# Block order, chain staggering and the last norms in a graph-layer kernel

## The edit

The small block (32 rows) is now k = 32, the first of each chain, and all later ones are full; a zero row stands in front of adj_t. Chains 0 and 1 go in step, one block ahead of chains 2 and 3. Products follow their count by one pair instead of two at the end (the last 10 pairs). Sums of chains 0 and 1 are saved by VectorE instead of ScalarE. The last norms work in place in x1b, with a buffer of squares per chain and four sets of small buffers; the squares of chains 2 and 3 are ScalarE's, those of 0 and 1 GpSimd's; the root and the reciprocal become one ScalarE function, whose first use is 40 tiles before the end, and the order of the last steps on VectorE and TensorE is new.

```diff
@@ -34,7 +34,6 @@
 
 
 BLK = P - 1
-FIRST_BLK = N - BLK * (N // BLK)
 NB = N // BLK + 1
 PAIRS = GROUPS // 2
 RING = 16
@@ -43,8 +42,7 @@
 SC = 4
 
 
-STEPS = NB + PAIRS - 1
-PAIR_ORDER = [(NB - 1 - (s - m), m) for s in range(STEPS) for m in reversed(range(PAIRS)) if 0 <= s - m < NB]
+PAIR_ORDER = [(NB - 1 - s + m // 2, m) for s in range(NB + 1) for m in range(PAIRS) if 0 <= s - m // 2 < NB]
 PAIR_AT = {pair: j for j, pair in enumerate(PAIR_ORDER)}
 ORDER = [(k, 2 * m + 1 - h) for k, m in PAIR_ORDER for h in range(2)]
 AT = {tile: n for n, tile in enumerate(ORDER)}
@@ -55,7 +53,7 @@
 
 def lag(j):
 
-    return 3 if j < 119 else 2
+    return 3 if j < len(PAIR_ORDER) - 10 else 1
 
 
 def used_by(j):
@@ -65,7 +63,8 @@
 
 def block_rows(k):
 
-    return (0, 1, FIRST_BLK) if k == 0 else (FIRST_BLK + BLK * (k - 1) - 1, 0, P)
+
+    return (BLK * k, 0, P) if k < NB - 1 else (BLK * k + 1, 1, N - BLK * k)
 
 
 
@@ -149,7 +146,7 @@
         sums = sb("sums", [P, TILES, UNITS], fp32)
         small = sb("small", [P, 4, TILES], fp32)
         share = sb("share", [P, TILES, UNITS], fp32)
-        ln = sb("ln", [P, 3, 5, QB], fp32)
+        ln = sb("ln", [P, 1 + PAIRS, 5, QB], fp32)
 
         acc = [es.enter_context(nc.psum_tensor(f"acc{i}", [P, ZC], fp32)) for i in range(BANKS)]
         zb = [es.enter_context(nc.psum_tensor(f"zb{i}", [P, QC], fp32)) for i in range(2)]
@@ -239,13 +237,12 @@
         def sums_of(m):
             return acc[UNITS - 1 - m]
 
-        def last_rows(m):
-
-            return (scores[:, i, 0:QB * D].rearrange("p (t d) -> p t d", d=D) for i in (m % 2, 2 + m % 2))
+        def last_squares(m):
+            return scores[:, m, 0:QB * D].rearrange("p (t d) -> p t d", d=D)
 
         def last_sums(m):
 
-            return scores[:, m % 2, QB * D:2 * QB * D]
+            return scores[:, m, QB * D:2 * QB * D]
 
         def last_products(m):
 
@@ -256,7 +253,7 @@
 
         def ln_of(n):
 
-            return ln[:, 0 if n < BATCHES else 1 + n % 2, :, :]
+            return ln[:, 0 if n < BATCHES else 1 + n - BATCHES, :, :]
 
         block = es.enter_context(nc.Block())
 
@@ -417,20 +414,18 @@
                 split_x1(m)
 
             def last_square(m):
-                y, square = last_rows(m)
+                y = x1b[:, pair_rows(m), :]
                 pool.wait_ge(last_sum, m + 1)
-                nc.gpsimd.tensor_tensor(square, y, y, ALU.mult).then_inc(last_squared, 1)
+                nc.gpsimd.tensor_tensor(last_squares(m), y, y, ALU.mult).then_inc(last_squared[m], 1)
 
             def last_multiply(m):
-                y, _ = last_rows(m)
+                y = x1b[:, pair_rows(m), :]
                 pool.wait_ge(last_inv, m + 1)
-                nc.gpsimd.tensor_tensor(x1b[:, pair_rows(m), :], y, ln_of(BATCHES + m)[:, 2, :].unsqueeze(2).broadcast_to([P, QB, D]),
-                                        ALU.mult).then_inc(out_ready[m], 1)
+                nc.gpsimd.tensor_tensor(y, y, ln_of(BATCHES + m)[:, 2, :].unsqueeze(2).broadcast_to([P, QB, D]), ALU.mult).then_inc(out_ready[m], 1)
 
             last_square(0)
             last_square(1)
             last_multiply(0)
-            last_square(2)
             last_multiply(1)
             last_multiply(2)
 
@@ -475,13 +470,16 @@
 
             def save_sums(m):
                 act.wait_ge(w_used, PAIR_AT[0, m] + 1)
-                if m >= 2:
-                    act.wait_ge(sums_multiplied, m - 1)
-                nc.scalar.activation(last_sums(m), sums_of(m)[:, :], ACT.Copy).then_inc(sums_saved, 1)
+                nc.scalar.activation(last_sums(m), sums_of(m)[:, :], ACT.Copy).then_inc(sums_saved[m], 1)
+
+            def last_square(m):
+                y = x1b[:, pair_rows(m), :]
+                act.wait_ge(last_sum, m + 1)
+                nc.scalar.activation(last_squares(m), y, ACT.Square).then_inc(last_squared[m], 1)
 
             def last_roots(m):
                 act.wait_ge(last_var, m + 1)
-                nc.scalar.activation(ln_of(BATCHES + m)[:, 2, :], ln_of(BATCHES + m)[:, 1, :], ACT.Sqrt).then_inc(last_root, 1)
+                nc.scalar.activation(ln_of(BATCHES + m)[:, 2, :], ln_of(BATCHES + m)[:, 1, :], ACT.Abs_reciprocal_sqrt).then_inc(last_root, 1)
 
             def row_read(n):
 
@@ -499,19 +497,15 @@
                 nc.scalar.activation(weights[:, n % RING, :], vb[n % 3], ACT.Relu, bias=floor[:, first:first + 1]).then_inc(w_made, 1)
                 if n == 3:
                     share_exp(1)
-                for m in range(2):
-                    if n == 2 * TAKE_AT[m] + 1:
-                        save_sums(m)
-                if n == TOTAL - 3:
-
-                    nc.scalar.activation(ln[:, 0, 4, :], power[:, :], ACT.Sqrt, scale=-1.0)
+                if n == TOTAL - 40:
+
+                    nc.scalar.activation(ln[:, 0, 4, :], power[:, :], ACT.Abs_reciprocal_sqrt, scale=-1.0)
             save_sums(2)
+            save_sums(3)
             last_roots(0)
-            save_sums(3)
+            last_square(2)
             last_roots(1)
-            y, square = last_rows(3)
-            act.wait_ge(last_sum, 4)
-            nc.scalar.activation(square, y, ACT.Square).then_inc(last_squared, 1)
+            last_square(3)
             last_roots(2)
             last_roots(3)
 
@@ -672,32 +666,30 @@
                                         below[:, 0:1], None, ALU.mult).then_inc(parts_saved, 1)
                 yield
 
+            def save_sums(m):
+                dve.wait_ge(w_used, PAIR_AT[0, m] + 1)
+                nc.vector.tensor_copy(last_sums(m), sums_of(m)[:, :]).then_inc(sums_saved[m], 1)
+
             def last_a(m):
-                y, _ = last_rows(m)
+                y = x1b[:, pair_rows(m), :].rearrange("p (h t) d -> p h t d", h=2)
                 dve.wait_ge(sums_multiplied, m + 1)
                 dve.wait_ge(x1b_ready, 2 * m + 2)
-                if m >= 2:
-                    dve.wait_ge(out_ready[m - 2], 1)
-                nc.vector.tensor_tensor(y.rearrange("p (h t) d -> p h t d", h=2), last_products(m),
-                                        x1b[:, pair_rows(m), :].rearrange("p (h t) d -> p h t d", h=2), ALU.add).then_inc(last_sum, 1)
+                nc.vector.tensor_tensor(y, last_products(m), y, ALU.add).then_inc(last_sum, 1)
 
             def last_b(m):
-                _, square = last_rows(m)
-                dve.wait_ge(last_squared, m + 1)
-                for _ in paced(variance(square, BATCHES + m, slice(0, QB), last_var)):
+                dve.wait_ge(last_squared[m], 1)
+                for _ in paced(variance(last_squares(m), BATCHES + m, slice(0, QB), last_var)):
                     pass
 
             def last_c(m):
-                y, _ = last_rows(m)
-                at, n = slice(0, QB), BATCHES + m
                 dve.wait_ge(last_root, m + 1)
-                link(nc.vector.reciprocal(ln_of(n)[:, 2, at], ln_of(n)[:, 2, at]))
-                for _ in paced(polish(n, at, last_inv)):
+                for _ in paced(polish(BATCHES + m, slice(0, QB), last_inv)):
                     pass
-                if m == PAIRS - 1:
-                    dve.wait_ge(last_inv, m + 1)
-                    nc.vector.tensor_tensor(x1b[:, pair_rows(m), :], y, ln_of(n)[:, 2, :].unsqueeze(2).broadcast_to([P, QB, D]),
-                                            ALU.mult).then_inc(out_ready[m], 1)
+
+            def last_multiply(m):
+                y = x1b[:, pair_rows(m), :]
+                dve.wait_ge(last_inv, m + 1)
+                nc.vector.tensor_tensor(y, y, ln_of(BATCHES + m)[:, 2, :].unsqueeze(2).broadcast_to([P, QB, D]), ALU.mult).then_inc(out_ready[m], 1)
 
             for g in range(GROUPS - 2):
                 for q in reversed(range(UNITS)):
@@ -736,21 +728,26 @@
                 for _ in range(2):
                     while jobs and next(jobs[0], jobs) is jobs:
                         jobs.pop(0)
+                if j == PAIR_AT[0, 0] + 1:
+                    save_sums(0)
+                if j == PAIR_AT[0, 1] + 1:
+                    save_sums(1)
             for job in jobs:
                 for _ in job:
                     pass
             last_a(0)
+            last_a(1)
             last_b(0)
-            last_a(1)
+            last_b(1)
             last_c(0)
-            last_b(1)
             last_a(2)
             last_c(1)
+            last_a(3)
             last_b(2)
-            last_a(3)
+            last_b(3)
             last_c(2)
-            last_b(3)
             last_c(3)
+            last_multiply(3)
 
         @block.tensor
         def _(pe):
@@ -859,8 +856,8 @@
                 blocks = fills(m)[i]
                 for j, k in enumerate(blocks):
                     row, at, _ = block_rows(k)
-                    tile, down = divmod(row - at, P) if k else (0, -1)
-                    for part in range(1 + (down > 0)):
+                    tile, down = divmod(row - at - 1, P) if k else (0, -1)
```

(17 more changed lines are left out.)

## The computation

```python
def _layernorm(x, axis=-1, eps=1e-05):
    m = jnp.mean(x, axis=axis, keepdims=True)
    v = jnp.var(x, axis=axis, keepdims=True)
    return (x - m) / jnp.sqrt(v + eps)

# x [4096, 64], adj [4096, 4096] of 0 and 1 (density 0.000488), N = 4096, d = 64
def L0(x, r, A, ...):
    aggregated = (x @ W_obj + b_obj) + A.T @ (x @ W_nobj + b_nobj) + (r @ W_rel + b_rel)
    scores = (x @ Wa_w[:d] + (r @ Wa_w[d:]).T + Wa_b) * A
    attention = jax.nn.softmax(scores, axis=1)
    return x @ W_skip + b_skip + jnp.einsum('ij,ik->ik', attention, aggregated)

def L1(x, adj, weight, bias):
    support = x @ weight
    mask = (adj != 0)
    rank = jnp.cumsum(mask, axis=1)
    deg = rank[:, -1:]
    k = jnp.minimum(deg, 100.0)
    pos = rank - (deg - k)
    w = mask * jnp.where(pos > 0, 0.5 ** (k - pos), 0.0)
    return w @ support + bias

x = _layernorm(x + L0(x, ...))
x = _layernorm(x + L1(x, adj, weight, bias))
```

## Baseline

| what | us |
|---|---|
| median of 3 runs | 375.09 |
| profiled execution: its time, its span | 375.58, 373.8 |
| TensorE matmuls busy | 334.4 (89%) |
| ScalarE busy | 324.2 (87%) |
| VectorE busy | 292.0 (78%) |
| GpSimd busy | 140.4 (38%) |
| mean transfer rate over the span | 372 GB/s (139.02 MB) |

### Its profile

One profiled execution on the slowest core, in us unless ns is written; L12 is line 12 of the kernel. 1 busy time (PEld: TensorE's weight loads), 2 busy tenths in 40 slices (PEclk: granted clock), 3 DMA queues, 4 the chain that ended last, 5 costly groups with the idle time before them and its releaser, 6 DMA issues.

```text
span 373.8 us, 12457 instructions
## 1 busy us (share of the span) xinstructions
PE 334.4 (89%) x4936; PEld 218.4 (58%) x4936; DVE 292.0 (78%) x544; ACT 324.2 (87%) x554; POOL 140.4 (38%) x295
## 2 busy tenths in 40 slices
PE   3998989999989899998859999999999999999970
PEld 3976767677767676766634544444445555555440
DVE  3777989899989899998975788777767676665475
ACT  1668888999898989897897999999999999999861
POOL 5715558511111111111780474647372907000042
PEclk9999999999999999999998999999999999999995
DMA  7999899999999999999999999999999999999213
GB/s 272 416 408 407 302 364 369 412 408 408 406 409 405 408 405 408 408 407 409 407 406 409 409 407 408 409 406 408 408 409 408 405 410 407 407 408 323 78 30 84
DMA packets 40745, 139.02 MB, mean 372 GB/s; under 512 B 6896, under 2 KB 7280, under 8 KB 40688
## 3 DMA queue, kind: packets, MB, share of 16 engines
q1 hardware_dynamic: 40400, 138.00, 94.1%
q10 hardware_dynamic: 288, 0.23, 0.2%
HBM read 137.17 MB, written 1.05 MB: 370 GB/s over the span
## 4 chain that ended last, share of the span: by engine, by line
PE 68%; DMA 15%; DVE 7%; issue 6%; ACT 4%; SPq 0%; DVEq 0%; ACTq 0%
PE acc L817 22%; PE acc L851 15%; PE zb L807 14%; PE zb L835 12%; DMA ahead<-in_adj_t 9%; DMA area_a<-in_adj_t 4%; PE zb L777 4%; DVE scores L601 2%; ACT scores L461 2%; ACT area_z L499 1%; DMA ahead<-in_xr_t 1%; PE zb L867 1%; PE acc L764 1%; DVE ahead L725 1%; DVE ln L634 1%
## 5 line engine op out<-in xcount | busy, mean ns | idle before, releaser
L499 ACT ACTIVATE area_z<-zb,floor 128x512 uint16<-128x512 f32 x264 | 158.2, 715 | 6.4 <-PE zb L835 5.8
L461 ACT ACTIVATE scores<-scores,negmax 128x1024 f32<-128x1024 f32 x128 | 146.4, 1145 | 17.6 <-POOL negmax L362 13.7
L601 DVE CUSTOM_DVE_ANT_0 scores<-area_a,zb 128x1024 f32<-128x1024 f32 x120 | 140.0, 1217 | 11.8 <-PE zb L807 9.0
L817 PEld LDWEIGHTS acc<-parts,area_a 128*128 128x128 bf16 x2880 | 101.4, 98 | 41.0 <-issue 13.0
L817 PE MATMUL acc<-parts,area_a 128*128 128x64 bf16 x2880 | 107.1, 193 | 10.9 <-issue 10.6
L851 PE MATMUL acc<-area_z,parts 128*64 128x512 bf16 x792 | 109.4, 380 | 0.2 <-ACT area_z L499 0.2
L807 PE MATMUL zb<-area_z 128*128 128x512 bf16 x256 | 76.5, 380 | 2.4 <-DVE top L601 1.7
L725 DVE COPY ahead<-area_z 1x1024 uint16<-1x1024 uint16 x64 | 48.9, 769 | 28.1 <-ACT area_z L499 16.3
L725 DVE COPY area_a<-area_z 1x1024 uint16<-1x1024 uint16 x64 | 50.3, 787 | 22.3 <-DMA area_a<-in_adj_t 13.5
L851 PEld LDWEIGHTS acc<-area_z,parts 128*64 128x64 bf16 x792 | 48.7, 109 | 30.3 <-ACT area_z L499 2.4
L362 POOL TENSOR_SCALAR negmax<-top 128x1 f32<-128x1 f32 x116 | 24.2, 209 | 109.1 <-DVE top L601 109.1
(11 more groups left out here) (96 smaller groups left out, 226.2 us busy)
## 6 DMA issues: line engine op xcount, KB each, us to landing
area_a<-in_adj SPq DMA_DIRECT2D x30, 2048.0 KB, 12.6
ahead<-in_adj_t SPq DMA_DIRECT2D x64, 512.0 KB, 15.7
area_a<-in_adj_t SPq DMA_DIRECT2D x64, 512.0 KB, 15.6
ahead<-in_adj SPq DMA_DIRECT2D x2, 2048.0 KB, 15.6
ahead<-in_xr_t SPq DMA_DIRECT2D x4, 512.0 KB, 7.5
out<-rows_kept SPq DMA_DIRECT2D x4, 256.0 KB, 2.6
ahead<-in_adj_t SPq DMA_DIRECT2D x4, 128.0 KB, 15.6
vecs<-in_vecs ACTq DMA_DIRECT2D x1, 161.0 KB, 2.7
```

Source lines behind the costliest of these rows:

```text
L461: nc.scalar.activation(scores[:, n % SC, :], scores[:, n % SC, :], ACT.Exp, bias=negmax[:, g * GT + t, q:q + 1], accum_out=sums[:, g * GT ...
L499: nc.scalar.activation(weights[:, n % RING, :], vb[n % 3], ACT.Relu, bias=floor[:, first:first + 1]).then_inc(w_made, 1)
L601: nc.vector.tensor_tensor_reduce(out=scores[:, n % SC, :], in0=unit_area(g, q)[:, t, :], in1=zb[n % 2][:, :], scale=1.0, scalar=-3.0e38, o ...
L817: last = mm(acc[q][:, b * D:(b + 1) * D], upper(unit_area(g, q)[:, t, b * P:(b + 1) * P]), parts[:, row + 1, k * D:(k + 1) * D], start=g = ...
```

## Expected

The adj_t transfers were taken to pace the counting stage: last full panel at 346.3, weights ending at 350.3, then norms of 10.2 and 3.0 to the end give a span of 363.5, median 364.9 us, range 362.4 to 369.5.

## On the chip

The edit saved 0.72% of the run time.

The changed kernel takes 371.84 us (median of 5, 370.52 to 373.36) against 375.09 us (5 runs, 373.24 to 375.54): a ratio of 0.9928, 95% interval 0.9902 to 0.9954, so 3.3 us by the medians where 10.2 were forecast. The gain is clear of the noise but under 2%. The profiled execution took 371.84 us with a span of 369.9.

What follows compares the result with a forecast made beforehand.

Steps and rivals of the forecast that it cites:

- work moves from behind the last full landing to where a backlog is worked off: Counting stage: small block first, where some 4 us of backlog is worked off; two pairs left behind the last block but one.
- the 1.11 that was read from a count of 18 tiles in 10 us: Counting stage: ScalarE makes weights at 1.11 us a pair, against 1.28 us for a 512 KB panel's transfer.
- the rival by which it never does: Counting stage: ScalarE, held near 1.28 us a pair, never works off the backlog; about 376 us, slower given 0.04.
- the last full panel landing at 346.3 us: End of the adj_t transfers: 1.84 MB from 341.25 at full rate takes 4.5 us, so landing at about 346.3.
- allowed 0.5 us for engines that lag: End of the adj_t transfers: an allowance for lagging engines, added to the bytes over the full rate.
- the forecast saving of 9 us in the weights: End of the counting stage: weights end at 350.3 in place of 359.2, 9 us less.
- a small panel brings almost no transfer time: Counting stage: the four 128 KB panels cost ScalarE and TensorE as much as full ones but almost no transfer time.
- From the last landing to the last weights: End of counting: row copy 0.74, count some 0.6, two weight tiles 0.6 each, about 1.3 more: 346.3 to 350.3.
- The norms: Behind the last weights: 11.5 us shrinks to 10.2 as reciprocals, the table load (1.28) and two saves (0.6 each) leave.
- The rest to the end of the span: Behind the norms' last multiply: 3.0 us to the end of the span, as before.
- 350.3 were forecast for the weights: Counting stage: the last weights end at 350.3 us in place of 359.2.
- 363.5: Whole kernel: forecast span of the profiled execution, some 10.3 less than 373.8.

## Afterwards

### Why the prediction had the direction and missed the size

The kernel was forecast at 364.9 us (range 362.4 to 369.5), 10.2 faster, and took 371.84, 3.3 faster.

- **The main cause of the gain is the place of the small block.** With it alone put back to the end the changed kernel took 373.86 us (0.9978 of the kernel before, 0.9956 to 0.9999), and the change without the new order of the chains, but with the small block first, 371.43 us (0.9909, 0.9887 to 0.9931); the whole change has 0.9928 (0.9902 to 0.9954). So the place is worth 0.5 to 0.7% (1.9 to 2.6 us). With the small block last and the old order, so that only the saves, the shorter lag of the products, the table load and the norms were new, it took 373.88 us, about 0.2% less than the kernel before (0.9958 to 0.9998); and the order gave nothing that was measured. It was forecast that work moves from behind the last full landing to where a backlog is worked off, and this holds: from the end of the transfers to the end of the weights it was 8.6 us before and is 5.05 after, 7.3 with the small block alone put back, and ScalarE's first wait came at 312 instead of 292 us when the small block alone went to the front in the old order. ScalarE needs 1.17 us a pair (184 tiles in 107.79 us), not the 1.11 that was read from a count of 18 tiles in 10 us, which rounds up; it caught up all the same, so the rival by which it never does is out.

- **The step that failed: the last full panel landing at 346.3 us.** The transfers ended at 350.8, 4.5 us later. The forecast divided the remaining bytes by the full rate, 408 GB/s, and allowed 0.5 us for engines that lag. The bytes alone were through 1.7 us later than in that sum (347.5 in place of 345.8), and the lag was 3.3 us and not 0.5. The transfer engines do not finish together: the rate fell from 410 GB/s at 343 us to nothing at 350.8, while the same bytes at full rate would have been through at 347.5, and a landing waits for the last of them (the last panel's on record is at 351.18). The fall stood in the trace of the kernel before (305, 233, 216 and on to 56 GB/s from 341 to 350 us) and was read as bytes and not as a time. With both kernels ending their transfers at 350.8, the forecast saving of 9 us in the weights could not come from an earlier landing. Landings held the work up to the third panel from the end, which landed at 348.69 and had its row carried at 348.78. The last two landed over a microsecond before their rows were carried (the last at 351.18, its row at 352.33): these waited for the weights of the block before.

- **The premise that a small panel brings almost no transfer time failed too.** Beside the 0.3 us that the bytes of each need, the four of them cost 3.6 us of full rate at 175 to 188 us in the changed kernel, with the engines busy throughout; with the small block last the same stretch has no such dip. That is 1.2 us for each, nearly the 1.28 of a full panel. With the last 32 panels cut to 64 rows the queue moved 203 to 206 GB/s at a busy share of 1.03 to 1.04, and the kernel took 378.03 us, slower for half of the bytes. At the end of the queue this slowness seems to cost less, as it falls into the stretch where engines run out of work anyway. So part of the gain is given back: with the small block moved to the front the transfers ended 2.0 us later with the new order of the chains (348.8 to 350.8) and 2.4 with the old one (349.2 to 351.6), while the time behind them to the last weights shrank by 2.3 and 3.5. These terms come from one execution of each kernel, and their net (0.2 and 1.2 us) is less than the medians give (2.0 and 2.45), so they show the two directions and not the sizes. The Trainium skill, in "SBUF — State Buffer", section "Door 1: The DMA port swizzle", has partitions 0 to 63 on 8 of 16 ports; the 205 GB/s for 64 rows against 408 for 128 agree with that.

- **From the last landing to the last weights** 4.0 us were forecast, 5.05 measured from the end of the transfers, 1.05 more. A table load at 329 us, when ScalarE had just caught up, and a bunch of three products at 341 us (1.06 us idle) left it a little behind, and a multiplication of sums stood ahead of the last counts (1.19 us idle). With all three taken away (the load at the start of the stage, the products' lag shortened in two steps, the multiplication behind the last count) it was 3.6 us, but the kernel took 372.06 us, no less: the norms started later by 1.0, and nothing of it is seen in the median.

- **The norms** were forecast to shrink from 11.5 to 10.2 us and shrank to 10.77 (from 11.40, as the last weights before ended at 359.36 and not at 359.23). The forecast counted the table load and two saves as leaving this stretch, but in the kernel before they stood ahead of the last weights (load at 356.70, saves at 351.27 and 356.08, last weights at 358.11), so their going could not shorten what came behind. The rest to the end of the span took 3.3 us in place of 3.0.

Summed on the trace: 350.3 were forecast for the weights and it was 355.85 (5.55 more), 0.57 more in the norms, 0.3 behind them, together 6.4, which is 369.9 less 363.5. What stays open is why the parts of a transfer finish 7 us apart. The sixteen completions of one panel lie 7.5 us apart for the last panel and 7.7 for one in the full queue (329.63 to 337.31), so it is not made by the end of the queue; every kernel here shows it, and none was made to change it. It was not tried to give the small block more partitions.

### What to carry to other kernels

Where a queue paces a stage, do not price a transfer by its total bytes: here 64 rows took as long as 128 (1.28 us), and 32 rows still 1.2 us. Take the end of the queue from the last slice with any rate, not from bytes over the full rate. Put short blocks, whose compute costs as much as a full one, where the compute is behind for another reason, not behind the last landing. Read an engine's pace from a long unbroken row of its timeline (184 tiles in 107.79 us), since a count in a 10 us stretch is off by up to one.

### What was not expected of the hardware

- 64 rows of 4 KB move at 203 to 206 GB/s with all engines shown busy; 128 rows at 408. Four transfers of 32 rows among full ones took 1.2 us each. Queued, the 64-row transfers landed 25.2 us after their issue in place of 15.8.
- The 16 transfer engines run out of work over some 7 us (343 to 350.8 us), with full panels at the end as well as with small ones. The sixteen completions of a single panel are as far apart in the full queue.
- A polish step of VectorE on 128x8 elements took 1.03 us (at 364.66) where the others took 0.17, just when GpSimd multiplied from 364.63 for 1.04 us; in the kernel before the same happened at 362.87 (1.00 us, GpSimd from 362.80). The Trainium skill says in "SBUF — State Buffer", section "Who interferes with whom", that the two share an exclusively locked pair of ports, and that the later one waits; the trace agrees, and it adds 0.86 us to the last chain of norms.
